# Graph attention, last stage: dividing the exponentials by their sums on ScalarE instead of scaling the summed messages on VectorE

**Profile.** How to read it: one execution, slowest core, us unless ns; L and a number is a source line. 1 busy time by engine, 2 the same in 40 slices (tenths; PEclk the granted TensorE clock), 3 DMA queues, 4 the chain that set the end, 5 groups by cost and what they waited for, 6 DMA issues and landing times. The chain is left out here.

```text
span 4700.9 us, 112490 instructions
## 1 busy us (share of the span) xinstructions
PE 3885.3 (83%) x18923; PEld 3543.9 (75%) x18923; DVE 4034.0 (86%) x18201; ACT 2807.3 (60%) x5386; POOL 3465.5 (74%) x3587
## 2 busy tenths in 40 slices
PE   7888878887888888888888888888889889659987
PEld 6887777787787777777787777877878778647665
DVE  7898889898898988888888888888989889659997
ACT  3666556665566666666666566665666566425566
POOL 1677777777777777777777777777777777747877
PEclk6555555555555555555555555555555555579999
DMA  7554555555454555555555455555555554779996
GB/s 197 156 143 138 127 137 138 127 149 133 137 136 130 144 135 128 138 136 135 136 128 144 135 134 139 130 137 136 135 137 138 135 131 137 139 266 377 357 335 236
DMA packets 360007, 752.82 MB, mean 160 GB/s; under 512 B 180494, under 2 KB 238827, under 8 KB 346087
## 3 DMA queue, kind: packets, MB, share of 16 engines
q1 hardware_dynamic: 225793, 391.01, 34.8%
q0 software_dynamic: 121024, 351.52, 21.8%
q10 hardware_dynamic: 12400, 2.60, 0.5%
HBM read 552.85 MB, written 187.79 MB: 158 GB/s over the span
## 5 line engine op out<-in xcount | busy, mean ns | idle before, releaser
L818 POOL DMA_INDIRECT rec_dram<-recs,place_i x3145 | 3027.4, 963 | 982.9 <-issue 936.9
L1007 PE MATMUL ps_feat<-w_in,edge_in 83*128 83x128 f32 x6464 | 1592.5, 428 | 143.0 <-ACT recs L1033 102.2
L989 PE MATMUL ps_look<-free_rec,lo_hotT 128*128 128x98 f32 x6464 | 1610.1, 431 | 3.8 <-ACT lo_hotT L1055 3.8
L1007 PEld LDWEIGHTS ps_feat<-w_in,edge_in 83*128 83x128 f32 x6464 | 1472.9, 333 | 157.4 <-issue 118.5
L860 DVE SCALAR_TENSOR_TENSOR matches<-ids_b,digit,ps_const 128x128 bf16<-128x128 int16 (+3 forms) x3232 | 1570.7, 541 | 10.7 <-issue 9.6
L989 PEld LDWEIGHTS ps_look<-free_rec,lo_hotT 128*128 128x128 f32 x6464 | 1474.2, 333 | 4.0 <-ACT lo_hotT L1055 4.0
L979 PE MATMUL ps_cnt<-hi_hot,lo_hot 128*128 128x98 bf16 x3232 | 415.2, 280 | 461.9 <-ACT free_rec L1106 316.7
L979 PEld LDWEIGHTS ps_cnt<-hi_hot,lo_hot 128*128 128x128 bf16 x3232 | 274.3, 133 | 644.5 <-ACT free_rec L1106 453.3
L870 DVE CUSTOM_DVE_ANT_0 picked<-hi_hot,ps_look 128x98 f32<-128x98 bf16 x3232 | 630.3, 251 | 143.9 <-issue 134.6
L1060 ACT ACTIVATE edge_in<-ids_b,minus_p 64x1024 f32<-64x1024 int16 x404 | 463.9, 1148 | 431.3 <-issue 424.6
L1033 ACT ACTIVATE recs<-ps_feat 128x512 f32<-128x512 f32 x808 | 482.1, 597 | 256.7 <-DMA rec_dram<-recs,place_i 154.8
(11 more groups left out here) (220 smaller groups left out, 2922.6 us busy)
## 6 DMA issues: line engine op xcount, KB each, us to landing
ids_b<-id_dram SPq DMA_DIRECT2D x404, 768.0 KB
rec_dram<-held ACTq DMA_DIRECT2D x6200, 0.4 KB
rec_dram<-held SPq DMA_DIRECT2D x3784, 0.4 KB
rec_dram<-recs,place_i POOLq DMA_INDIRECT x3145
edge_in<-in_attr SPq DMA_DIRECT2D x404, 72.0 KB
w_in<-kv_dram SPq DMA_DIRECT2D x404, 24.0 KB
qx_dram<-qx SPq DMA_DIRECT2D x7, 679.0 KB
kv_dram<-kvt SPq DMA_DIRECT2D x14, 336.0 KB, 3.7
```

The lines of the kernel that those rows point to most:

```text
L818: pool.indirect_dma_start(rec_dram[:, :], bass.IndirectOffsetOnAxis(place_i[j][:, m:m + 1], 0), recs[j][:, m, 0:ROW], None).then_inc(scatt ...
L989: last = nc.tensor.matmul(ps_look[j % NS][:, m, 0:NB], lo_hotT[jp % 2][:, edges_of(j, m)], free_rec[j % 2][:, :], start=True, stop=True)
L1007: last = nc.tensor.matmul(ps_feat[j % 2][:, m, :], edge_in[jp][0:K_ROWS, tile], w_in[jp][0:K_ROWS, :], start=True, stop=True)
```

**Old kernel.**

- median of 3 runs: 4699.67 us (4697.15 to 4704.51)
- the profiled execution: 4702.94 us, span 4700.9 us
- VectorE (DVE) busy in the span: 4034.0 us (86%)
- TensorE (PE) busy in the span: 3885.3 us (83%)
- GpSimd (POOL) busy in the span: 3465.5 us (74%)
- ScalarE (ACT) busy in the span: 2807.3 us (60%)
- last stage, first to last `top`: 4150.2 to 4683.9 us

**Reference program.**

```python
qe = q[s] * scale + (edge_attr @ q_rpe_w + q_rpe_b)      # per edge, 4 heads x 8
ke = k[t] + (edge_attr @ k_rpe_w + k_rpe_b)              # per edge, 4 heads x 8
ve = v[t] + (edge_attr @ v_rpe_w + v_rpe_b)              # per edge, 4 heads x 16
compat = einsum('ehd,ehd->eh', qe, ke)
m = segment_max(compat, s)
ex = exp(compat - m[s])
den = segment_sum(ex, s)
attn = ex / (den[s] + 1e-16)
out = segment_sum((ve * attn[..., None]).reshape(e, 64), s)
x = layernorm(x + out)
```

**Modification.** ScalarE adds the small constant to the sums right behind the exponentials, and VectorE inverts them right behind `dot`. In a new function, `shares`, ScalarE then multiplies the exponentials of each of the four heads by the inverted sum, in PSUM, and after that copies GpSimd's part to SBUF; before, that copy took the undivided exponentials and came ahead of the small constant. VectorE no longer scales the gathered sums, and makes its product with values in one piece behind `total`, where there were two pieces, one ahead of and one behind `residual` and `total`. GpSimd has one slot of each tile less, VectorE one more (5 instead of 6 at the least).

```diff
-        on_pool = [max(6, (3 * s - 60) // 4) for s in slots]
+        on_pool = [max(5, (3 * s - 64) // 4) for s in slots]
...
-            def scale(b):
-                i = b % 2
-                dve.wait_ge(whole, b + 1)
-                dve.wait_ge(den_inv, b + 1)
-                dve.tensor_tensor(by_head(acc[i]), by_head(acc[i]),
-                                  den[b % RB][:, :].unsqueeze(2).broadcast_to((P, H, VD)), ALU.mult).then_inc(scaled, 1)
-
             def residual(b):
-                dve.wait_ge(scaled, b + 1)
+                dve.wait_ge(whole, b + 1)
...
                 if b + 1 < NB:
                     dot(b + 1)
-                if 2 <= b < NB + 2:
-                    scale(b - 2)
                 if b < NB:
-                    i, s, own = b % 2, slots[b], slots[b] - on_pool[b]
-                    half = own // 2
-                    dve.wait_ge(prob_copied, b + 1)
-                    products_of_values(dve, rec[b % RB], ps_prob[i][:, :, 0:half], msg[i], 0, half)
+                    invert(b)
                 if 2 <= b < NB + 2:
                     residual(b - 2)
                 if b + 1 < NB:
                     total(b + 1)
                 if b < NB:
-                    products_of_values(dve, rec[b % RB], ps_prob[i][:, :, half:own], msg[i], half, own).then_inc(dve_spent, 1)
+                    i, s, own = b % 2, slots[b], slots[b] - on_pool[b]
+                    dve.wait_ge(prob_copied, b + 1)
+                    products_of_values(dve, rec[b % RB], ps_prob[i][:, :, 0:own], msg[i], 0, own).then_inc(dve_spent, 1)
                 if g is not None:
                     group(g, 0)
-                if b < NB:
-                    invert(b)
                 if g is not None:
                     group(g, 1)
                 if b + 1 < NB:
                     top(b + 1)
...
             def softmax(b):
-                i, s, k = b % 2, slots[b], on_pool[b]
+                i, s = b % 2, slots[b]
                 act.wait_ge(topped, b + 1)
                 exps(ps_prob[i][:, :, 0:s], ps_lg[i][:, :, 1:s + 1], neg[b % RB], den[b % RB]).then_inc(expd, 1)
                 act.wait_ge(expd, b + 1)
+                act.activation(den[b % RB][:, :], den[b % RB][:, :], ACT.Identity, bias=tiny[:, 0:1]).then_inc(den_safe, 1)
+
+            def shares(b):
+                i, s, k = b % 2, slots[b], on_pool[b]
+                act.wait_ge(den_inv, b + 1)
+                for h in range(H):
+                    last = act.activation(ps_prob[i][:, h, 0:s], ps_prob[i][:, h, 0:s], ACT.Copy, scale=den[b % RB][:, h:h + 1])
+                last.then_inc(shared, 1)
+                act.wait_ge(shared, b + 1)
                 if b >= 2:
                     act.wait_ge(pool_spent, b - 1)
                 act.activation(prob_s[i][:, :, 0:k], ps_prob[i][:, :, s - k:s], ACT.Copy).then_inc(prob_copied, 1)
-                act.activation(den[b % RB][:, :], den[b % RB][:, :], ACT.Identity, bias=tiny[:, 0:1]).then_inc(den_safe, 1)
...
             softmax(0)
+            shares(0)
             for b in range(last_step):
...
                 for t in ready_at[b]:
                     normalise(t)
+                if b + 1 < NB:
+                    shares(b + 1)
                 if 2 <= b < NB + 2:
                     statistics(b - 2)
```

More of the change, by code:

```diff
@@ L1587, in attend_stage @@
             sem(n) for n in ("den_safe", "den_inv", "prob_copied", "dve_spent", "pool_spent", "summed"))
-        whole, scaled, added, spreads = (sem(n) for n in ("whole", "scaled", "added", "spreads"))
+        whole, shared, added, spreads = (sem(n) for n in ("whole", "shared", "added", "spreads"))
         rooted, grouped, normed = (sem(n) for n in ("rooted", "grouped", "normed"))
@@ L1847, in invert, with residual @@
                 dve.reciprocal(den[b % RB][:, :], den[b % RB][:, :]).then_inc(den_inv, 1)
-            def scale(b):
-                i = b % 2
+            def residual(b):
                 dve.wait_ge(whole, b + 1)
-                dve.wait_ge(den_inv, b + 1)
-                dve.tensor_tensor(by_head(acc[i]), by_head(acc[i]),
-                                  den[b % RB][:, :].unsqueeze(2).broadcast_to((P, H, VD)), ALU.mult).then_inc(scaled, 1)
-            def residual(b):
-                dve.wait_ge(scaled, b + 1)
                 if b >= YB:
```

**Effect.** New time over old: 1.0019, so close to no change.

The changed kernel took 4709.1 us (median of 20 runs, 4703.5 to 4713.8), the kernel before, in as many runs beside it, 4698.9 us (4693.6 to 4705.7). The ratio is 1.0019, with a 95% interval of 1.0012 to 1.0025: about 9 us slower, forecast 4706. The profiled execution after has a span of 4707.9 us.

What follows compares the result with a forecast made beforehand. The prediction took VectorE, almost never idle in the last stage, as the bound, with the gathers close behind. Its terms, -11 + 10 + 4 + 1 + 3 = +7 us, gave 4706 us, range 4689 to 4724.

Steps and rivals of the forecast that it cites:

- plain steps: Some 88 undisturbed tiles: VectorE loses scaling and a product's fixed part, gains a slot; estimated 0.13 us a tile, -11 us.
- closes of groups: Where a group of tiles is closed, eight times: statistics, root and two table loads come 1.3 us later, +10 us.
- last 14 tiles: End of the last stage, with two normalisations a step: an estimated +4 us.
- first and last tile: First and last tile of the last stage: each takes longer, together +1 us.
- clock: TensorE in the last stage: its clock after the longer gaps costs +3 us.
- The warning that VectorE had only some 4% to gain: Last stage, 4300 to 4400 us: transfers at 0.96, so a faster VectorE has some 4% before it meets the gathers.
- 4722 us (clearly slower): Each longer gap drops TensorE's clock, ScalarE's chain bounds the plain step and its gain goes: 4722 us; chance of slower 0.42.
- 4690 us: Plain steps: the gathers leave room and each step gains 0.25 us, giving 4690 us; chance of faster 0.2.

**Why the prediction was right, and what in it was not.**

The forecast was 4706 us, 7 us more than the kernel before, as the sum of -11 (plain steps), +10 (closes of groups), +4 (last 14 tiles), +1 (first and last tile) and +3 (clock). The measured time is 4709.1 against 4698.9 us. A step here is the time from one tile's maximum on VectorE to the next; a close is the pair of steps in which a group of tiles is completed, with two table loads on ScalarE; a quiet step is the shortest of its number of slots. The main cause was named: ScalarE's four scalings push the statistics, the square root and its two table loads at the close of each group, and VectorE waits behind them. In the trace the closes hold 7.4 of the 10 us, and in a second trace 6.7 us.

- **The closes, forecast +10 us, the main cause.** With the square root made from a table that stays loaded, the kernel before took 4685.3 us and the changed kernel 4685.7 us: the loss is gone. With the scalings left out the changed kernel took 4688.3 instead of 4700.6 us, and the 14 steps at seven closes fell from 84.1 to 77.1 us, against 76.7 in the kernel before. At the close looked at, the table loads came 0.86 us later, not 1.3 (0.8 to 1.7 us over the seven): the four scalings overlap and take 0.80 us together, where four full durations and the copy had been counted. The trace shows +7.4 us in these steps.
- **The plain steps, forecast -11 us: mis-sized.** I counted 0.13 us a tile over 88 tiles. With a quarter of the gathers and the table loads taken away from both kernels, the change gained 3.2 us in all (4676.0 against 4679.2): 0.2 to 0.3 us in a quiet step at 36 to 40 slots, nothing at 32, and at 28 slots a loss of 0.06. With full gathers even these 3.2 us were not to be had (4685.7 against 4685.3). The warning that VectorE had only some 4% to gain before it meets the gathers was in the text, but not in the sum. In the window from 4300 to 4400 us the transfers stood at a share of 0.96 in both kernels, and VectorE, busy for 99.15 of the 100 us before, was busy for 93.09.
- **Why the gain ends at 32 slots.** It isn't the scalings: without them the quiet steps were nearly the same down to 28 slots (4.64 against 4.70 us there). The trace shows VectorE waiting ahead of the moved reciprocal, 8.8 us in all in 26 steps, as here in a quiet step of 28 slots of the changed kernel:

```profile
4615.66 0.30 ACT L1943 ACTIVATE den<-den,tiny 128x4 f32<-128x4 f32 x1
...
4615.99 0.18 DVE L1847 RECIPROCAL den<-den 128x4 f32<-128x4 f32 x1 [0.25 <-ACT den L1943]
```

  VectorE also has one slot more: moved alone, on the kernel before, this slot made the quiet steps 0.06 us longer at 29, 30 and 32 slots, but not at 28. That the wait makes up the rest is read from the trace; no run took it away.
- **The clock, forecast +3 us.** With three matmuls made over again at each close the sums behind the close looked at took 3.94 instead of 5.37 us, and the kernel 4697.0 instead of 4700.6 us. The 3.6 us agree with the forecast but are not clear of the noise, and the clock fell in the kernel before too (granted 0.97 from 4500 to 4600 us), so how much of the loss it is stays open.
- **The last 14 tiles, forecast +4 us, and the first and last tile, +1 us.** The step from 25 to 24 slots is longer where it is quiet (4.76 against 4.29 us, and 4.29 with the scalings left out), but over these tiles the traces of both kernels are full of longer steps at the small groups: they sum to 70.5 and 71.4 us in two traces of the changed kernel, against 69.2 us. The term was too large. Behind the last maximum the changed kernel took 1.6 us more, which is near the +1 us; the first tiles vary too much from trace to trace to say.
- **The ways to 4722 us (clearly slower) and to 4690 us** did not come. For the first, the clock would have had to fall at each longer gap and ScalarE to bind the plain step: the granted clock stayed at 0.97 or above in the windows from 4200 to 4600 us, and down to 28 slots the plain steps were not bound by the scalings. For the second the gathers would have had to leave room, which they did not. Neither time was worked out from the sum: its terms give about 4718 us with the gain of the plain steps gone, and about 4696 us with 0.25 us a tile in place of 0.13.

So the mechanism of the loss was right and the total was in part luck: the gain in the plain steps was counted far too large, and so, by less, were the losses at the closes and in the last tiles, and the two errors made up for each other.

**What to carry to other kernels.**

A chain that hides in the plain step is to be priced where the pipeline is disturbed: work put on an engine with idle time can cost most where that engine has a long task now and then, here a change of tables, and taking that task away (8 us from the kernel before, 15 us from the changed one) was worth more here than all the rest. Before work is taken off the fullest engine, look at the runner-up in the same window: at a DMA share of 0.96 a shorter step only waited for its records later on. And move an operation only after looking at what now stands ahead of it in its queue: four small scalings of the summed messages, put behind the root on ScalarE in the kernel before, made it 15 us slower (4706.9 us), although they stood off the chain of the plain step.

**What was not expected of the hardware.**

- At a close of the changed kernel TensorE idled 1.31 us and then 0.85 us between matmuls, and its granted clock then fell to 0.50 (1.2 GHz instead of 2.4): 18 matmuls took 5.37 us instead of 3.94. With three matmuls made over again at each close (1.53 us at this one) the granted clock was 1.00 from 4200 to 4600 us.
- The transfers gave 385 GB/s from 4200 to 4300 us of the changed kernel and 356 in the next window, at shares of 0.98 and 0.96. In a second trace it was 380 and 360, in the kernel before 373 and 364. So the changed kernel found no room above the 364 GB/s of the kernel before in the middle of the stage, though a faster pace had been held just ahead of it; why the pace falls from one window to the next is not shown.
